# State-space layer and linear attention on one Trainium2 core: the last quarter's readouts split three to five, side work placed anew, first loads in order of use

**Profile.** The page is one execution under the profiler, slowest core; times in us unless marked ns, Lnnn a source line. Parts: engine busy times, 40 slices in busy tenths (PEclk is TensorE's granted clock), DMA queues, the critical chain, the costliest instruction groups (busy, mean ns, idle before and its releaser), DMA issues. The chain is left out here.

```text
span 4868.8 us, 74187 instructions
## 1 busy us (share of the span) xinstructions
PE 4386.4 (90%) x21344; PEld 3125.0 (64%) x21344; DVE 4078.1 (84%) x5003; ACT 3251.8 (67%) x7813; POOL 4004.3 (82%) x1860
## 2 busy tenths in 40 slices
PE   6898888988898989989888999889977999999998
PEld 3666666666666666666666666666655665666665
DVE  2999999999999999999999999999995666565664
ACT  2777778888787777787877877778763333333332
POOL 1999999999999999999999999999994434333342
PEclk9999999999999999999999999999988999999999
DMA  5111111111111111111111111111113222232321
GB/s 197 40 44 47 44 45 46 44 45 54 58 60 45 44 47 44 45 46 44 49 57 54 57 45 46 44 44 44 42 63 113 81 93 96 86 102 86 99 84 46
DMA packets 122573, 301.02 MB, mean 62 GB/s; under 512 B 15409, under 2 KB 20785, under 8 KB 121714
## 3 DMA queue, kind: packets, MB, share of 16 engines
q1 hardware_dynamic: 122226, 296.91, 17.7%
HBM read 245.35 MB, written 51.51 MB: 61 GB/s over the span
## 5 line engine op out<-in xcount | busy, mean ns | idle before, releaser
L783 POOL TENSOR_TENSOR dbu<-du,bc 128x1024 f32<-128x1024 f32 x1024 | 2507.1, 2580 | 110.6 <-DMA bc<-b_scratch 106.4
L487 ACT ACTIVATE dA<-dt,c_A 128x256 f32<-128x256 f32 x4096 | 1700.4, 464 | 564.1 <-DVE hC L651 563.8
L740 DVE TENSOR_TENSOR_SCAN hS<-dA,dbu 128x512 f32<-128x512 f32 x1024 | 1228.4, 1210 | 178.4 <-ACT dA L487 79.5
L794 POOL TENSOR_TENSOR hS<-hS,bc 128x1024 f32<-128x1024 f32 x512 | 1322.7, 2583 | 4.8 <-DVE hS L740 4.8
L740 DVE TENSOR_TENSOR_SCAN dA<-dA,dbu 128x512 f32<-128x512 f32 x1024 | 1207.6, 1213 | 45.8 <-POOL dbu L783 33.8
L320 PE MATMUL Y<-c_ident,hC 128*128 128x128 f32 x4096 | 571.7, 285 | 134.1 <-DVE hC L651 133.6
L320 PEld LDWEIGHTS Y<-c_ident,hC 128*128 128x128 f32 x4096 | 494.7, 147 | 268.4 <-DVE hC L651 183.6
L651 DVE TENSOR_TENSOR hC<-dA,bc 128x1024 f32<-128x1024 f32 x512 | 614.0, 1199 | 0.0
L320 PEld LDWEIGHTS Y<-c_ident,hS 128*128 128x128 f32 x4096 | 490.8, 145 | 123.3 <-issue 72.5
L320 PE MATMUL Y<-c_ident,hS 128*128 128x128 f32 x4096 | 558.2, 281 | 7.2 <-POOL hS L794 6.0
L378 PE MATMUL side<-sh_tile,sh_weights 128*128 128x256 f32 x2048 | 502.9, 396 | 61.1 <-ACT sh_tile L498 60.4
(11 more groups left out here) (132 smaller groups left out, 5469.2 us busy)
## 6 DMA issues: line engine op xcount, KB each, us to landing
bc<-b_scratch SPq DMA_DIRECT2D x256, 512.0 KB, 3.8
sh_tile<-in_x SPq DMA_DIRECT2D x64, 512.0 KB, 6.1
o_scratch<-oS SPq DMA_DIRECT2D x64, 256.0 KB, 2.0
sh_tile<-o_scratch SPq DMA_DIRECT2D x32, 512.0 KB, 4.7
sh_tile<-gate_scratch SPq DMA_DIRECT2D x32, 512.0 KB, 5.7
x_scratch<-p_x_in SPq DMA_DIRECT2D x32, 512.0 KB, 3.1
p_xr<-x_scratch SPq DMA_DIRECT2D x32, 512.0 KB, 6.7
out<-p_xr SPq DMA_DIRECT2D x32, 512.0 KB, 2.9
```

Of the source, the lines that this page charges most:

```text
L487: last = act.activation(dA[:, q % A_RING, e, :], dt[j % 2][:, e, :], ACT.Exp, scale=C["A"][:, 2 * j + e, n:n + 1])
L740: dve.tensor_tensor_scan(out.rearrange("p e t -> p (e t)"), dA[:, q % A_RING, :, :].rearrange("p e t -> p (e t)"), dbu[(q // 2) % B_RING][ ...
L783: gps.tensor_tensor(dbu[p % B_RING][:, :, :, :], du[j % 2][:, :, :].unsqueeze(1).broadcast_to([P, 2, 2, GT]), bc[:, 0, n:n + 2, :].unsquee ...
L794: gps.tensor_tensor(h, h, bc[:, 1, n:n + 2, :].unsqueeze(2).broadcast_to([P, 2, 2, GT]), ALU.mult).then_inc(hcP_done, 1)
```

**Starting point.**

- median of 3 executions: 4877.25 us (4874.19 to 4877.48)
- the profiled execution's own time: 4870.69 us
- its span, first to last instruction: 4868.8 us
- granted TensorE clock, mean: 0.967
- busy, share of the span: PE 90%, PEld 64%, DVE 84%, ACT 67%, POOL 82%

**Reference program.**

```python
# layer 0, cut to what matters
shift, scale, gate = split(silu(c) @ ada_w.T + ada_b, 3)
xn = layernorm(x) * (1 + scale) + shift
x_in, z = split(xn @ in_proj_w.T, 2)                   # 1024 channels each
u = silu(causal_conv4(x_in) + conv_b)
dt_r, B, C = split(u @ x_proj_w.T, [64, 80])           # rank 64, 16 states
dt = softplus(dt_r @ dt_proj_w.T + dt_proj_b)
h[t] = h[t-1] * exp(dt[t] * A) + (dt[t] * u[t]) * B[t]  # for 1024 channels x 16 states
y[t] = sum over states of h[t] * C[t]  + u[t] * D
x = x + gate * ((y * silu(z)) @ out_proj_w.T)
# layer 1: q, k, v of layernorm(x); softmax of k over positions, of q over each head;
# y = q @ (k^T v); then film scale and shift, silu, an output product, and x + that
```

**Change tried.** Three things, in one diff.

1. In the last quarter of each group the kinds become `GDGDDGDD`: GpSimd reads out three pairs, VectorE five. A group then has 15 readouts on GpSimd and 17 on VectorE. The slots of `SIDE`, the take-up points of TensorE, the ends of the quarters and the norm statistics are written anew for that.
2. The first loads are issued in another order and from two engines. SyncE in `setup` issues what is needed first, and the first x behind it. ScalarE, behind its last activation of `setup`, issues the film weights and the input projection. SyncE issues the gate weights, the gate bias and the output projection at the start of `mamba`.
3. TensorE makes all 16 film products at the start of pass at = -2, waits for the input projection at q = 49 of that pass, and for the gate weights just ahead of the gate product.

```diff
-KINDS = ["GGDGDGDD"] * 4
+KINDS = ["GGDGDGDD", "GGDGDGDD", "GGDGDGDD", "GDGDDGDD"]
-D_ACC = {4: [8, 12, 16, 18], 5: [8, 10, 12, 16, 18]}
-G_ACC = {4: [7, 11, 14, 17], 3: [5, 12, 17]}
+D_ACC = {4: [9, 12, 17, 18], 5: [8, 10, 12, 16, 18]}
+G_ACC = {4: [8, 11, 14, 18], 3: [9, 11, 17]}
 SIDE = [
-    ("Z", 0, 0, [0, 0, 2, 2]),
+    ("Z", 0, 0, [0, 1, 1, 2]),
...
-    ("XI", 2, 1, [8, 8, 9, 9]),
-    ("O", 0, -1, [10, 10, 11, 11, 12, 13, 13, 14]),
-    ("CV", 1, 1, [15, 15, 17, 17]),
-    ("DT", 2, 0, [21]),
-    ("XI", 3, 1, [25, 26, 27, 28]),
-    ("CV", 2, 1, [27, 27, 28, 29]),
-    ("DT", 3, 0, [31]),
+    ("XI", 2, 1, [9, 9, 10, 10]),
+    ("O", 0, -1, [14, 15, 16, 17, 17, 18, 19, 20]),
+    ("CV", 1, 1, [15, 15, 15, 17]),
+    ("DT", 2, 0, [23]),
+    ("XI", 3, 1, [25, 26, 26, 28]),
+    ("CV", 2, 1, [27, 27, 29, 30]),
+    ("DT", 3, 0, [29]),
...
-    ("CV", 3, 1, [35, 36, 37, 38]),
-    ("Z", 2, 0, [38, 39, 40, 41]),
-    ("Z", 3, 0, [41, 42, 43, 44]),
+    ("CV", 3, 1, [36, 37, 38, 39]),
+    ("Z", 2, 0, [38, 38, 41, 41]),
+    ("Z", 3, 0, [39, 39, 43, 43]),
+    ("XN", 0, 2, [44]),
     ("XP", 0, 1, [44, 45, 46, 47]),
-    ("XN", 0, 2, [44]),
-    ("XN", 1, 2, [48]),
+    ("XN", 1, 2, [47]),
...
-YZ_AT = [19, 35, 51, 67]
-YT_AT = [19, 36, 52, 68]
-YF_AT = [22, 36, 55, 69]
-DMM_AT = [7, 23, 39, 55]
+YZ_AT = [20, 36, 52, 69]
+YT_AT = [21, 38, 54, 70]
+YF_AT = [23, 37, 56, 70]
+DMM_AT = [8, 24, 40, 56]
-Q_STATS, Q_AGGR, Q_RSTD, Q_NMR, Q_XHAT = 28, 31, 34, 35, 38
+Q_STATS, Q_AGGR, Q_RSTD, Q_NMR, Q_XHAT = 31, 34, 36, 36, 38
...
@@ mamba, SyncE @@
-            if inside(at, 2):
+            if at == -2:
+                for k in range(KC):
+                    sp.dma_start(gate_chunk(M, k), io["adaT"]...).then_inc(gate_w_in, 16)
+                sp.dma_start(oS[0][0:NB, :], io["b_gate"].partition_broadcast(NB)).then_inc(gbias_in, 16)
+                sp.dma_start(W["out"][:, :, :], io["outT"]...).then_inc(out_in, 16)
+            elif inside(at, 2):
@@ mamba, TensorE @@
                 if at == -2 and q == 0:
-                    film_products(0, 8)
-                if at == -2 and q == 50:
-                    film_products(8, 11)
-                if at == -1 and q == 40:
-                    film_products(11, 16)
+                    film_products(0, 16)
+                if at == -2 and q == 49:
+                    pe.wait_ge(win_in, 16 * KD)
@@ setup, SyncE @@
-        for k in range(KD):
-            sp.dma_start(W["in"][:, k, :], io["inT"]...[:, k, :]).then_inc(weights_in, 16)
...
-        sp.dma_start(M["bc"]..., film_v).then_inc(late_in, 16)
-        for k in range(KC):
-            sp.dma_start(gate_chunk(M, k), ada_v[:, k, 2 * D:3 * D]).then_inc(late_in, 16)
-        sp.dma_start(M["oS0"][0:NB, :], io["b_gate"].partition_broadcast(NB)).then_inc(gbias_in, 16)
-        sp.dma_start(W["out"][:, :, :], io["outT"]...).then_inc(out_in, 16)
+        sp.dma_start(shared["tile0"][:, :].rearrange("p (b d) -> p b d", b=GB),
+                     io["x"][0:GB, :, :].rearrange("b t d -> t b d")).then_inc(x_loaded, 16)
-        sp.wait_ge(weights_in, 16 * (6 + KD))
+        sp.wait_ge(weights_in, 16 * 6)
@@ setup, ScalarE @@
-        act.wait_ge(weights_in, 16 * (6 + KD))
+        act.wait_ge(weights_in, 16 * 6)
         act.activation(C["A"][:, :, :], C["A"][:, :, :], ACT.Exp).then_inc(a_exp, 1)
+        act.dma_start(M["bc"]..., io["filmW"]...).then_inc(film_in, 16)
+        for k in range(KD):
+            act.dma_start(W["in"][:, k, :], io["inT"]...[:, k, :]).then_inc(win_in, 16)
```

More of the change, by code:

```diff
@@ L59 @@
 ND, NGP = D_BASE[4], G_BASE[4]
-D_ACC = {4: [8, 12, 16, 18], 5: [8, 10, 12, 16, 18]}
-G_ACC = {4: [7, 11, 14, 17], 3: [5, 12, 17]}
+D_ACC = {4: [9, 12, 17, 18], 5: [8, 10, 12, 16, 18]}
+G_ACC = {4: [8, 11, 14, 18], 3: [9, 11, 17]}
 G_LAG = 3
 SIDE = [
-    ("Z", 0, 0, [0, 0, 2, 2]),
+    ("Z", 0, 0, [0, 1, 1, 2]),
     ("DT", 1, 0, [2]),
     ("Z", 1, 0, [2, 3, 5, 6]),
-    ("XI", 2, 1, [8, 8, 9, 9]),
-    ("O", 0, -1, [10, 10, 11, 11, 12, 13, 13, 14]),
-    ("CV", 1, 1, [15, 15, 17, 17]),
-    ("DT", 2, 0, [21]),
-    ("XI", 3, 1, [25, 26, 27, 28]),
-    ("CV", 2, 1, [27, 27, 28, 29]),
-    ("DT", 3, 0, [31]),
+    ("XI", 2, 1, [9, 9, 10, 10]),
[5 more added lines that the diff above has]
+    ("DT", 3, 0, [29]),
     ("O", 1, -1, [31, 31, 32, 33, 33, 34, 35, 35]),
-    ("CV", 3, 1, [35, 36, 37, 38]),
-    ("Z", 2, 0, [38, 39, 40, 41]),
-    ("Z", 3, 0, [41, 42, 43, 44]),
+    ("CV", 3, 1, [36, 37, 38, 39]),
+    ("Z", 2, 0, [38, 38, 41, 41]),
+    ("Z", 3, 0, [39, 39, 43, 43]),
+    ("XN", 0, 2, [44]),
     ("XP", 0, 1, [44, 45, 46, 47]),
-    ("XN", 0, 2, [44]),
-    ("XN", 1, 2, [48]),
+    ("XN", 1, 2, [47]),
     ("DT", 0, 1, [50]),
-    ("XI", 0, 2, [51, 51, 52, 53]),
-    ("XI", 1, 2, [51, 52, 53, 54]),
-    ("CV", 0, 2, [57, 59, 60, 61]),
+    ("XI", 0, 2, [50, 51, 52, 53]),
+    ("XI", 1, 2, [51, 52, 52, 53]),
+    ("CV", 0, 2, [57, 58, 60, 61]),
 ]
@@ L124, with mamba @@
 FAR = 1e30
-def mamba(nc, ctx, NG, W, C, M, io, shared, weights_in, first_in, late_in, gbias_in, out_in):
+def mamba(nc, ctx, NG, W, C, M, io, shared, weights_in, first_in, x_loaded, film_in, win_in):
     def sb(name, shape, dt=F32):
@@ L161, in mamba @@
     Y = ctx.enter_context(nc.psum_tensor("Y", [P, GB, 2 * P], F32))
-    x_loaded, b_stored = (sem(n) for n in ("x_loaded", "b_stored"))
+    b_stored, gate_w_in, gbias_in, out_in = (sem(n) for n in ("b_stored", "gate_w_in", "gbias_in", "out_in"))
     o_stored = [sem(f"o_stored{b}") for b in range(GB)]
@@ L273, in body @@
             ge, gp, gq = g + 2, g + 1, g - 1
-            if inside(at, 2):
+            if at == -2:
+                for k in range(KC):
+                    sp.dma_start(gate_chunk(M, k), io["adaT"].rearrange("(k p) n -> p k n", p=P)[:, k, 2 * D:3 * D]).then_inc(gate_w_in, 16)
+                sp.dma_start(oS[0][0:NB, :], io["b_gate"].partition_broadcast(NB)).then_inc(gbias_in, 16)
+                sp.dma_start(W["out"][:, :, :], io["outT"].rearrange("(k p) n -> p k n", p=P)).then_inc(out_in, 16)
+            elif inside(at, 2):
                 sp_wait(sp, filled["XN"], ge * 2)
@@ L399, in film_products @@
         def film_products(first, last):
-            pe.wait_ge(late_in, 16 * (1 + KC))
+            pe.wait_ge(film_in, 16)
             for n in range(first, last):
@@ L409, in gate_product @@
         def gate_product():
+            pe.wait_ge(gate_w_in, 16 * KC)
             for c in range(KC):
@@ L1279, with setup @@
 LN_G, LN_B, SHIFT, SCALE, F_SCALE, F_SHIFT, F_G, F_B = range(8)
-def setup(nc, ctx, NB, W, C, M, io, late_in, gbias_in, out_in):
+def setup(nc, ctx, NB, W, C, M, io, shared, x_loaded, film_in, win_in):
     def sb(name, shape, dt=F32):
@@ L1309, in _ @@
         ada_v = io["adaT"].rearrange("(k p) n -> p k n", p=P)
-        film_v = io["filmW"].rearrange("(k p) n -> p k n", p=P)
         sp.dma_start(C["ident"][:, :], io["ident"]).then_inc(early_in, 16)
@@ L1316, in _ @@
             sp.dma_start(cols[:, i, :], io[name]).then_inc(cols_in, 16)
-        for k in range(KD):
-            sp.dma_start(W["in"][:, k, :], io["inT"].rearrange("(k p) n -> p k n", p=P)[:, k, :]).then_inc(weights_in, 16)
         sp.dma_start(C["cb"][:, :], io["conv_b"]).then_inc(weights_in, 16)
@@ L1337, in _ @@
         act.activation(ec[:, :, :], cT[:, :, :], ACT.Exp, scale=-1.0).then_inc(silu_e, 1)
-        act.wait_ge(weights_in, 16 * (6 + KD))
+        act.wait_ge(weights_in, 16 * 6)
         act.activation(C["A"][:, :, :], C["A"][:, :, :], ACT.Exp).then_inc(a_exp, 1)
+        act.dma_start(M["bc"][:, :, :, :].rearrange("p a n t -> p (a n t)").rearrange("p (k n) -> p k n", k=KC),
+                      io["filmW"].rearrange("(k p) n -> p k n", p=P)).then_inc(film_in, 16)
+        for k in range(KD):
+            act.dma_start(W["in"][:, k, :], io["inT"].rearrange("(k p) n -> p k n", p=P)[:, k, :]).then_inc(win_in, 16)
     @block.tensor
@@ L1385, in _ @@
             dve.scalar_tensor_tensor(C["bm0"][:, :, k], ps[2][:, k * NB:(k + 1) * NB], cols[:, SHIFT, k:k + 1], t0[:, k, :], ALU.add, ALU.add)
-        dve.wait_ge(weights_in, 16 * (6 + KD))
+        dve.wait_ge(weights_in, 16 * 6)
         dve.tensor_scalar(C["ncb"][:, :], C["cb"][:, :], -1.0, None, ALU.mult)
@@ L1419, in program @@
                 M[name] = layer0.enter_context(nc.sbuf_tensor(name, shape, F32))
-            late_in, gbias_in, out_in = (layer0.enter_context(nc.semaphore(n)) for n in ("late_in", "gbias_in", "out_in"))
+            x_loaded, film_in, win_in = (layer0.enter_context(nc.semaphore(n)) for n in ("x_loaded", "film_in", "win_in"))
             with ExitStack() as ctx:
-                setup(nc, ctx, NB, W, C, M, io, late_in, gbias_in, out_in)
+                setup(nc, ctx, NB, W, C, M, io, shared, x_loaded, film_in, win_in)
             with ExitStack() as ctx:
-                mamba(nc, ctx, NG, W, C, M, io, shared, weights_in, first_in, late_in, gbias_in, out_in)
```

(1 more changed line is left out.)

2 lines of the change are left out of this document (removed).

**After the run.** The edit saved 1.5% of the run time.

The changed kernel takes 4801.63 us (median of 6 executions, 4799.74 to 4803.31), the kernel before, measured again beside it, 4875.91 us. The ratio is 0.9849, 95% interval 0.9837 to 0.9860: 1.5% faster. Forecast were 4800 us, 4784 to 4837, with 0.94 on faster. The total fits within 2 us. Of the two terms behind it, the start gave 12.2 us for a forecast 13.5. The loop's mean came out near the forecast, but its form did not: what it lost, it lost in one place, and that place had nothing to do with the readouts.

What follows compares the result with a forecast made beforehand. GpSimd, never idle in the main loop, was taken as the bound. Against the median of 4877.25 us, 64 us from the loop and 13.5 from the start, 77.5 in all, gave about 4800 us, range 4784 to 4837.

Steps and rivals of the forecast that it cites:

- the start: First loads up to GpSimd's first product: new order and earlier film products save 13.5 us, bounds 9 to 16.
- The bound: Main loop: GpSimd is never idle, at 2.317 us per instruction; one readout fewer takes 2.317 us off each group.
- a busier VectorE doesn't slow GpSimd: Main loop: GpSimd's products take the same 2.32 us beside a nearly idle or a full VectorE; no cost.
- The loop's term: Main loop, 32 groups: 109.2 us a group, 2.0 less than before, saving 64 us; bounds 74 and about 32.
- queues that meet within 0.1 us: Main loop: VectorE's work and other waits, 108.8 us a group, against GpSimd's 108.9; both cannot run without a gap.
- The 2.9 us for ScalarE and TensorE: Each group: VectorE's waits for ScalarE's dA and TensorE's Y, 2.90 us, added to its 105.9 us of work.
- GpSimd stays the only bound: Rival for the main loop: PE, ACT and DVE all have less than 108.9 us of work; 4790 us, chance 0.25.
- the loads win nothing: Rival for the start: gate weights come before the input projection, more film products precede the turning; 4813 us, chance 0.05.
- the bound of 53.7: Start: input projection lands by 53.7 us if SyncE's 4.2 MB of gate and output weights go before or between.
- the two tight places: Each group: third quarter's du at q = 28, last quarter's Y copy one q after the gating; cost put at nothing.
- the cover named for it: Main loop: VectorE's lead over GpSimd hides the tight places; if VectorE falls back, this cover is gone.
- VectorE as the bound: Rival for the main loop: VectorE's waits grow from 2.9 to 4.4 us, 110.3 a group; 4832 us, chance 0.17.

Runs made afterwards that it cites:

- eight activations: Changed kernel plus eight tiny 128x1 activations on ScalarE at the start of the first layer, where it waits anyway: 4786.94 us, ratio 0.9826.
- 14 and 18: Changed kernel with the second quarter also three to five, so 14 readouts on GpSimd and 18 on VectorE: 4834.09 us, ratio 0.9921.
- the split alone: Kernel before with only the new kinds, slots and take-up points, loads in the old order: 4800.41 us, ratio 0.9846.
- The old slots: Changed kernel with new kinds but old side-work slots, quarter ends, norm statistics and take-up points (last quarter's GpSimd pairs new): 4838.40 us, ratio 0.9929.

**Why the prediction was right, and where it was not.**

**The bound, right.** GpSimd was the bound and stays it; its pitch is 2.317 us in both kernels, and a readout taken off it is worth 2.3 us in each group that nothing disturbs. That a busier VectorE doesn't slow GpSimd held at 97% too.

**The loop's term, near in size by luck, wrong in kind.** The prediction had 109.2 us a group and 64 us. Measured are 109.4 as the mean of groups 1 to 31 ((3511.1 - 120.3) / 31, from the first product to the last's end), and 56 to 60 us by the pair of traces. But it laid the loss on queues that meet within 0.1 us, a little in every group ("two queues of equal length ... don't both run without a gap"). The runs show no such loss: with the stalls gone every group is 108.9 us. Some 10 us of loss were forecast for a reason that did not hold (0.3 us in each of 32 groups), and 12.5 us came from one that was not named. What failed is the step from VectorE's waits to GpSimd's. VectorE's work is the forecast 105.9 us, and in an undisturbed group it still idles 3.0 us, 105.9 + 3.0 = 108.9, but at no place where GpSimd needs it. (The sum itself leaves 0.5 us of waits for GpSimd in one sentence and adds 0.4 in the next; 0.5 would give 109.3.) The 2.9 us for ScalarE and TensorE, added as if they were fixed, also shrank. With the new slots and the eight activations they are 1.1 us by the profile's account, as the waits of twenty groups there add up to 12.9 + 7.4 + 1.4 = 21.7 us:

```profile
DVE hS L746 <- ACT dA L493: 12.9, 12, 1.5
DVE dA L746 <- ACT dA L493: 7.4, 20, 0.4
DVE hS L746 <- PE Y L325: 1.4, 1, 1.4
```

That account is a lower bound. At q = 38 VectorE waits 1.16 us in every group, and the profile gives it to GpSimd's product. But the exponential that the same scan needs arrives within 0.02 us of the product, and at 14 and 18 readouts, where the product is there 1.3 us before the exponential, the wait is the same 1.16 us and goes to ScalarE. Counted as ScalarE's it makes 2.2 us, still under 2.9. First with eight activations, then at 14 and 18:

```profile
1588.69 1.66 ACT L493 ACTIVATE dA<-dt,c_A 128x256 f32<-128x256 f32 x4
1589.75 1.22 DVE L746 TENSOR_TENSOR_SCAN hS<-dA,dbu 128x512 f32<-128x512 f32 x1 [1.16 <-POOL dbu L789]
```

```profile
1168.75 1.22 DVE L744 TENSOR_TENSOR_SCAN hS<-dA,dbu 128x512 f32<-128x512 f32 x1 [1.16 <-ACT dA L491]
```

The rival "GpSimd stays the only bound", 4790 us, described the loop better than the forecast, and the kernel with eight activations is that rival: 4787 us.

**The missing step.** Six stalls of 2.1 us behind the loop's jumps, 12.5 us, which the prediction did not name. It costed the five transfers on ScalarE at 3.3 us of issue time with nothing else to do, which is right (0.46 + 2.70), and overlooked that they also move the code behind them. The Trainium skill (Runtime: NRT & Kernel Launch, "Instruction fetch mechanics") says that an engine's code comes in blocks of 256 instructions, fetched ahead in sequence only, and that a taken branch out of the current window waits for its target's block. The traces agree that the jump costs a stop, of 2.4 to 3.6 us here. They also show a second one, at record 320: 1.4 to 4.1 us if the loop begins five records ahead of it, 1.2 to 1.7 us and hidden if it begins ten ahead in the split alone, absent if it begins behind it. That record 320 is the border of a block fits the Trainium skill, the moved loops and the code transfers during the stop, but no trace shows the border itself, nor the size of a block.

**Not additive, not foreseen.** By itself the new order of loads gives 11.7 us and the split 74.2. Together they gave 74.3. Net of the stalls that it causes, the loads' part brought nothing here; the rival "the loads win nothing" came out so in the total, though not for its reason, since the start was won.

**The start, right.** Forecast 13.5 us, measured 12.2. Input products at 51.1 to 53.9: 52.83. Film products 14.4 to 17.2 us: 15.74. The products did not wait for the input projection, whose last part landed at 45.8 us, between the forecast's 43 and 53.7. Its parts and SyncE's gate weights landed in turn, at one queue's rate in all. So the trace agrees with the rule of the Trainium skill (DMA: Bandwidth & Descriptors, "Issuing engines are not separate DMA queues") that the prediction draws on, but the bound of 53.7 laid all 4.2 MB of SyncE's ahead of the projection, and the 2 MB of the output projection landed behind it, at 55.7. The small projection ended at 88.1 instead of the 86.3 that the steps give: the first input products took 8.83 us, not 7.17, the granted clock being 0.81 on the mean from 52.8 to 61.7 us, so at the lower level of 1.2 GHz for a part of it.

**The placing, right in its cost, silent on its worth.** The prediction put the two tight places at nothing. At 15 and 17 that held: the wait for du came once, 0.9 us. At 14 and 18 it came in every group; the cover named for it, VectorE's lead, was indeed what went. The other place, the copy of Y in the last quarter, shows no wait; the copy in the second quarter does, the 1.16 us at q = 38. What the new slots are worth against the old ones, 40 us with the second stop in both kernels (gains of 74.3 and 34.2), was not forecast.

**The rivals.** VectorE as the bound at 15 and 17 did not come. The old slots and a further readout take 4838 and 4834 us, close to that rival's 4832, but they are other kernels and no test of it.

**What to carry to other kernels.**

When two changes each pay alone, measure them together before adding them up, and look at the groups one by one: a mean of 109.4 hid 24 groups at the floor and six behind a jump. A tuned loop should be checked for stalls behind its jump back each time code ahead of it changes (here it was ScalarE's; the other engines' code was not tried); eight instructions made in idle time gave 12.5 us here. A wait in a queue that isn't the bound is no fixed cost: it can go when work takes its place, or become the bound when that work stands at the wrong slot.

**What the runs showed of the hardware.**

The position of a loop in an engine's code decides whether the jump back costs one stop or two. With ScalarE's loop at record 315 of its stream every trace has the second stop at every jump, 1.9 to 4.6 us between neighbouring records; at 323 there is none, and the groups behind the jump are 2.1 us shorter. Whether the stop costs time is for the rest of the kernel to say: with the old split it costs none, at 15 and 17 it costs 2.1 us, at 14 and 18 3.2 us. Moving the loop alone cost 11.2 us on one kernel and gave 12.5 us on the other. An empty instruction without a wait, written into the kernel, neither appears in the trace nor moves the code.
